# Attention probabilities turned by 32x32 squares for three units of four, with a new order of softmax on ScalarE and VectorE

## The chip, the cores and the metric

The kernel runs on the 8 NeuronCores of one Trainium2 chip (two dies of four cores). Each core takes 8 of 64 batch entries, and the cores do not speak to each other. The time is device microseconds of the slowest core for one launch. PE is TensorE, ACT is ScalarE, DVE is VectorE, POOL is GpSimd, and SP is SyncE, whose queue issues every DMA here.

## The reference

The input x is (64, 128, 128) and the context (64, 77, 96), all in float32. Two transformer blocks follow each other. Each one computes

```python
x = cross_attention(layer_norm(x), layer_norm(x), Wq1, Wk1, Wv1, Wo1, bo1) + x   # self, 128 keys
x = cross_attention(layer_norm(x), context,       Wq2, Wk2, Wv2, Wo2, bo2) + x   # cross, 77 keys
x = (h * gelu(gate)) @ Wff2 + bff2 + x        # h, gate: halves of layer_norm(x) @ Wff1 + bff1
```

with 16 heads of 64, so that the inner width is 1024, and softmax(q k^T / 8) v in each head.

## The kernel before, in words

One program with a queue for each engine is written by hand. All engines loop over the same STEPS, and the order of their instructions inside a step is the order of the statements in each engine's loop. Semaphores join them. A layer has 73 steps (PERIOD): 32 of self-attention, 32 of cross-attention (UNITS each), and the feed-forward stage, whose first steps overlap the last attention work. A *unit* is 4 heads (HG) of one batch; a batch has 4 units (UPB), numbered q = 0 to 3.

Scores are made without q and k: for each head the product of its query and key weights (item "p", a_hi and a_lo) is multiplied by the keys (item "w", w_hi and w_lo), and make_scores multiplies the normalised rows by it. Many products are done as three matmuls of rounded parts (`three`, L558 to L562): ACT writes the rounded part hi of an item from PSUM (item_hi, L795 to L827), then DVE writes the rest lo (item_lo, L870 to L914), and this frees the item's PSUM bank, of which there are three in a ring. "v" items are values and need DVE only. "x" items are normalised rows turned by PE. Plan puts items on steps: of each step one item is `first`, the others are `rest`, and x items are mostly `late`.

For unit k of step S: PE makes scores at S (L664), DVE takes the negated maximum at S (L976), ACT takes the exponentials with their row sums at S+1 (EXP_LAG, L849, L829 to L838), DVE takes the reciprocal at S+1 (L997 to L1001), after the maximum of unit k+1, and POOL multiplies by it at S+1 (L547). The probabilities are turned at S+3 (T_LAG): for q = 0 by squares, for q = 1 to 3 by four PE transposes into tr_ps (turn_probs, L686 to L696), which ACT copies to pt (copy_turned, L840).

By squares means that DVE turns each 32x32 block (turn_squares, L949), SP stores the result in DRAM (turns, L435), waits for it, and fetches it back block row by block row (pt_sq, L441), which puts the blocks in their turned places. The unit's probabilities are then ready for the value product. move_squares (L428) does this once for each batch.

For q = 3, PE weighs the values at S+4 (weigh_values, L698, 32 matmuls into two ot_ps banks, the halves of the heads), ACT and DVE copy one half each (copy_weighed, L389), and PE projects at S+5 (project, L720), in cross-attention its second half at S+6. DVE adds the residual (L922) and takes row statistics. PE's scores of unit k need the exponentials of unit k-2 (L673), since there are two sc_ps banks.

On ACT a step is: exponentials of S-1, hi of the first item, copy of pt, copy of ot, hi of the late items of S-1 and of the rest items. On DVE: maximum of S, lo of the first item, reciprocal of S-1, squares of S-3, copy of ot, lo of the rest items, residual and statistics. SP issues weight loads at fixed steps (L447 to L471) ahead of the squares of the same step.

Of the kernel before, what the change touches and what calls it, by code (L numbers as in the profile page):

```python
# [12 lines left out]
P = 128  # L13
# [3 lines left out]
HG = 4  # L17
UPB = HEADS // HG
BY_SQUARES = 1
BY_PE = UPB - BY_SQUARES  # L20
LAYERS = 2
# [9 lines left out]
EXP_LAG, T_LAG, PV_LAG, Y_LAG = 1, 3, 4, 5  # L31
# [17 lines left out]
CROSS_W_AT = ([-7] + 4 * [-6] + [-4] + 3 * [-3] + 3 * [-2] + 2 * [-1] + 2 * [1],  # L49
              [2, 3, 4, 4, 5, 5, 6, 7, 8, 8, 9, 9, 10, 11, 12, 13])  # L50
# [23 lines left out]
class Plan:  # L74
# [13 lines left out]
    def __init__(self):  # L88
# [10 lines left out]
        for L in range(LAYERS):  # L99
# [28 lines left out]
            self.rows(cross + 6, L, 1, 1)  # L128
# [70 lines left out]
def in_two_steps(n, b):  # L199

    return n == 1 and b < B - 1
# [23 lines left out]
def block_kernel(nc, x_in, ctx_in, wqk, wv, wo, bo, par, w1, w2, turns, out):  # L225
# [20 lines left out]
    with ctx:  # L246
# [39 lines left out]
        sq = sb("sq", [P, SQUARES, BY_SQUARES * HG, SQUARE])  # L286
        pt_sq = sb("pt_sq", [P, SQUARES, BY_SQUARES * HG, SQUARE])
# [43 lines left out]
        turned, pt_s, squares_turned, stored, moved = sem("turned"), sem("pt_s"), sem("squares_turned"), sem("stored"), sem("moved")  # L331
# [26 lines left out]
        def wait_probs_free(engine, k):  # L358

            if k % UPB < BY_SQUARES:  # L360
                engine.wait_ge(squares_turned, k // UPB * BY_SQUARES + k % UPB + 1)
            else:
                engine.wait_ge(turned, turned_by_pe(k))

# [33 lines left out]
        def _(sp):  # L398
# [3 lines left out]

            def load_wv(L, n):
                sp.dma_start(raw_v[0:PHASES[n].E, :], wv[n][L]).then_inc(raw_v_in, 16)
# [23 lines left out]
            def move_squares(L, n, b):  # L428

                ab = att_batch(L, n, b)  # L430
                sp.wait_ge(squares_turned, (ab + 1) * BY_SQUARES)
                squares = PHASES[n].squares
                if ab:
                    sp.wait_ge(moved, moved_by(ab - 1))
                sp.dma_start(turns[:, 0:squares], sq[:, 0:squares].rearrange("p j h c -> p j (h c)")).then_inc(stored, 16)  # L435
                sp.wait_ge(stored, 16 * (ab + 1))
                if ab:
                    sp.wait_ge(pv, 2 * ab)
                for j in range(squares):
                    rows = min(SQUARE, (PHASES[n].J - j * SQUARE + 15) // 16 * 16)  # L440
                    sp.dma_start(pt_sq[j * SQUARE:j * SQUARE + rows].rearrange("c i h x -> c i (h x)"),  # L441
                                 turns[:, j].rearrange("(i c) x -> c i x", i=SQUARES)[0:rows]).then_inc(moved, 16)

            for S in STEPS:
                L, T = divmod(S, PERIOD)
                if L < LAYERS and S >= 0:
                    if T == 0:  # L447
                        sp.wait_ge(item_made, done("p", L, 0, 1, 1))
                        load_raw(L, 1, 0)
                        load_raw(L, 1, 1)  # L450
                    if T == 2:
# [4 lines left out]
                    if T == 3 and L:  # L456
                        sp.wait_ge(y_half, 2 * att_batch(L, 0, 0))
                        load_wo(L, 1)
                    if T == 28:
                        sp.wait_ge(item_made, done("p", L, 1, 1, 1))  # L460
                        sp.dma_start(raw_f, w1[L]).then_inc(f1_in, 16)
                    if T == 28 and L + 1 < LAYERS:
                        splits_done(("wv", L, 1, 1))
                        load_wv(L + 1, 0)
                    if T == UNITS + 12 and L + 1 < LAYERS:
                        sp.wait_ge(y_half, 2 * att_batch(L, 1, 0))
                        load_wo(L + 1, 0)
                    if T == UNITS + 19 and L + 1 < LAYERS:
                        splits_done(("f1", L, 0, 1))
                        load_raw(L + 1, 0, 0)  # L470
                        load_raw(L + 1, 0, 1)  # L471
# [13 lines left out]
        def _(pool):  # L485
# [31 lines left out]
            def split(what, L, n, half):  # L517
# [9 lines left out]
                if what == "f1":  # L527
                    src, hi, lo = raw_f[:, cols], f1_hi[:, cols], f1_lo[:, cols]
                    pool.wait_ge(f1_in, 16 * (L + 1))
# [10 lines left out]
            for S in STEPS:  # L540
                unit = unit_at(S - EXP_LAG)
# [15 lines left out]
        def _(pe):  # L557
# [41 lines left out]
            def item(it):  # L599
# [8 lines left out]
                if kind == "p":  # L608
                    _, L, n, r, odd = it
                    pe.wait_ge(raw_in[r], 16 * (2 * L + n + 1))  # L610
# [87 lines left out]
            def weigh_values(L, n, b, q, k):  # L698
# [10 lines left out]
                pe.wait_ge(item_out, done("v", L, n, b, 1))  # L709
                for half in range(2):  # L710
                    if half == 0:
                        pe.wait_ge(moved, moved_by(ab))
                    for h in range(half * HEADS // 2, (half + 1) * HEADS // 2):
                        u, t, col = h // HG, h % HG, h % (HEADS // 2) // 2 * P
                        turned_h = pt_sq[0:J, :, h, :] if u < BY_SQUARES else pt[0:J, u - BY_SQUARES, t * P:(t + 1) * P]
# [4 lines left out]
            def project(L, n, b, q, k, halves=range(2)):  # L720
                ab = att_batch(L, n, b)
                if b == 0:
                    pe.wait_ge(wo_in, 16 * (2 * L + n + 1))
# [70 lines left out]
        def _(act):  # L794
# [74 lines left out]
        def _(dve):  # L869
# [79 lines left out]
            def turn_squares(L, n, b, q, k):  # L949

                ab, squares = att_batch(L, n, b), PHASES[n].squares
                dve.wait_ge(probs_normed, k + 1)
                if q == 0 and ab:
                    dve.wait_ge(stored, 16 * ab)
                nc.vector.transpose(sq[:, 0:squares, HG * q:HG * (q + 1), :].rearrange("p j t c -> p t j c"),
# [14 lines left out]
            for S in STEPS:  # L970
                closing = S % PERIOD == CLOSING and S > 0
                unit = unit_at(S)
# [24 lines left out]
                unit = unit_at(S - EXP_LAG)  # L997
# [95 lines left out]
```

## Time and profile before

| | |
|---|---|
| median of 3 runs | 435.31 us (435.17 to 435.97) |
| the profiled execution | 434.61 us |
| its span on the slowest core | 432.8 us (431.4 to 432.8 over the cores) |
| granted TensorE clock | 0.999 to 1.000 on all cores |
| busy: PE, DVE, ACT, POOL | 420.8, 313.7, 333.0, 171.1 us |
| DMA | 25.98 MB, mean 60 GB/s |

The span goes from a core's first to its last instruction; what lies around it is 1.8 us here. Busy time of PE counts the pipelined end of each matmul, so that a next matmul can start before the one ahead of it has ended by the record. The distance between starts tells what a matmul holds of the engine.

### The profile page before, as it was taken

What the parts mean: (1) busy time and instruction counts of PE and PEld (TensorE: products, weight loads), DVE (VectorE), ACT (ScalarE), POOL (GpSimd) and SP (SyncE); (2) the same over time, 40 slices, a digit from 0 to 9 for tenths busy, and PEclk for the clock granted to TensorE, in tenths of its full rate; (3) what the DMA queues carried; (4) which work ended last, traced back from release to release, by engine and by line L of the source; (5) the groups of instructions that cost most, each with busy time, mean ns of one, the idle gap of its engine ahead of it and who ended that gap; (6) DMA issues with size and microseconds to landing.
All of it is one profiled execution on the core that took longest, in us unless ns stands there. A gap on an engine that the chain in (4) does not pass through costs nothing.

```text
span 432.8 us, 10613 instructions; the slowest of 8 cores (431.4 to 432.8 us)
## 1 busy us (share of the span) xinstructions
PE 420.8 (97%) x3574; PEld 377.8 (87%) x3574; DVE 313.7 (72%) x780; ACT 333.0 (77%) x1343; POOL 171.1 (40%) x220
## 2 busy tenths in 40 slices
PE   7989999999999999999999999999999999999997
PEld 7878888888997998888988889898899898898897
DVE  2978777797767866865779876869776777676554
ACT  2787887888887888886367978788898788889722
POOL 2546553424232754531222546434433332635220
PEclk9999999999999999999999999999999999999999
DMA  7932011110410134110022111110131111111101
GB/s 194 243 116 63 32 27 48 50 52 29 142 46 17 41 95 144 39 53 17 0 86 87 48 51 51 48 48 28 27 97 51 35 35 37 35 52 50 35 3 48
DMA packets 24374, 25.98 MB, mean 60 GB/s; under 512 B 3648, under 2 KB 19520, under 8 KB 24320
## 3 DMA queue, kind: packets, MB, share of 16 engines
q1 hardware_dynamic: 24320, 25.30, 19.7%
q8 instruction: 29, 0.48, 0.5%
q14 instruction: 25, 0.20, 0.2%
HBM read 17.42 MB, written 7.86 MB: 58 GB/s over the span
## 4 chain that ended last, share of the span: by engine, by line
PE 86%; DVE 5%; DMA 3%; ACT 3%; issue 1%; SPq 1%; POOL 1%; DVEq 0%
PE ot_ps L716 14%; PE ot_ps L728 13%; PE it_ps L560 9%; PE tr_ps L695 9%; PE it_ps L562 8%; PE it_ps L561 8%; PE sc_ps L560 7%; PE sc_ps L561 6%; PE sc_ps L562 6%; PE tr_ps L743 2%; DMA x<-in_x 2%; PE ot_ps L743 2%; PE it_ps L618 1%; ACT probs L835 1%; PE it_ps L580 1%
## 5 line engine op out<-in xcount | busy, mean ns | idle before, releaser
L547 POOL TENSOR_TENSOR probs<-probs,rrec 128x308 f32<-128x308 f32 (+1 forms) x128 | 111.5, 871 | 193.6 <-DVE rrec L1001 193.3
L835 ACT ACTIVATE probs<-sc_ps,nmax 128x128 f32<-128x128 f32 (+1 forms) x512 | 170.8, 355 | 2.5 <-DVE nmax L977 2.1
L835 ACT ACTIVATION_READ_ACCUMULATOR probs<-sc_ps,nmax 128x1 f32 x512 | 109.4, 214 | 0.0
L886 DVE TENSOR_TENSOR w_lo<-it_ps,w_hi 128x312 fp32r<-128x312 f32 (+1 forms) x128 | 73.7, 583 | 34.0 <-ACT w_hi L809 32.6
L809 ACT CAST w_hi<-it_ps 128x312 fp32r<-128x312 f32 (+1 forms) x128 | 64.8, 510 | 29.4 <-PE it_ps L562 26.4
L977 DVE TENSOR_REDUCE nmax<-sc_ps 128x4 f32<-128x308 f32 (+1 forms) x128 | 73.3, 573 | 10.2 <-PE sc_ps L562 9.5
L846 ACT COPY pt<-tr_ps 128x512 f32<-128x512 f32 (+1 forms) x96 | 56.9, 593 | 18.3 <-PE tr_ps L695 17.3
L728 PE MATMUL ot_ps<-wo_sb,ot 128*128 128x128 f32 x512 | 64.7, 275 | 0.0
L728 PEld LDWEIGHTS ot_ps<-wo_sb,ot 128*128 128x128 f32 x512 | 60.8, 192 | 0.0
L695 PE MATMUL tr_ps<-ident,probs 128*128 128x128 f32 (+1 forms) x384 | 57.7, 272 | 0.0
L560 PE MATMUL sc_ps<-w_hi,xt_hi 128*128 128x312 f32 (+1 forms) x128 | 51.5, 402 | 2.3 <-ACT probs L835 2.3
L695 PEld LDWEIGHTS tr_ps<-ident,probs 128*128 128x128 f32 (+1 forms) x384 | 47.7, 143 | 4.9
L716 PE MATMUL ot_ps<-pt,v_sb 128*64 128x128 f32 (+1 forms) x768 | 47.4, 273 | 0.0
L895 DVE COPY v_sb<-it_ps 128x512 f32<-128x512 f32 (+1 forms) x64 | 42.7, 677 | 4.7 <-PE it_ps L562 3.3
L561 PE MATMUL sc_ps<-w_lo,xt_hi 128*128 128x312 f32 (+1 forms) x128 | 45.0, 351 | 0.0
L562 PE MATMUL sc_ps<-w_hi,xt_lo 128*128 128x312 f32 (+1 forms) x128 | 44.8, 350 | 0.0
L716 PEld LDWEIGHTS ot_ps<-pt,v_sb 128*64 128x64 f32 (+1 forms) x768 | 43.1, 137 | 0.0
L560 PE MATMUL it_ps<-xt_hi,a_hi 128*128 128x256 f32 x128 | 38.0, 297 | 2.1 <-DVE xt_lo L919 1.4
L562 PE MATMUL it_ps<-xt_hi,a_lo 128*128 128x256 f32 x128 | 36.1, 282 | 0.0
L561 PE MATMUL it_ps<-xt_lo,a_hi 128*128 128x256 f32 x128 | 36.0, 282 | 0.0
L560 PEld LDWEIGHTS sc_ps<-w_hi,xt_hi 128*128 128x128 f32 x128 | 24.1, 189 | 9.7 <-ACT probs L835 3.7
L394 ACT COPY ot<-ot_ps 128x512 f32<-128x512 f32 x32 | 18.7, 585 | 14.7 <-PE ot_ps L716 14.7
(100 smaller groups left out, 772.7 us busy)
## 6 DMA issues: line engine op xcount, KB each, us to landing
pt_sq<-turns SPq DMA_DIRECT2D x96, 64.0 KB, 2.0
turns<-sq SPq DMA_DIRECT2D x16, 256.0 KB, 2.0
turns<-sq SPq DMA_DIRECT2D x16, 192.0 KB, 1.9
raw<-in_wqk SPq DMA_DIRECT2D x4, 512.0 KB, 5.8
wo_sb<-in_wo SPq DMA_DIRECT2D x4, 512.0 KB, 8.0
raw<-in_wqk SPq DMA_DIRECT2D x4, 448.0 KB, 8.8
hid<-in_wv SPq DMA_DIRECT2D x2, 512.0 KB, 6.8
raw<-in_w SPq DMA_DIRECT2D x2, 512.0 KB, 4.6
```

The costliest lines, as they stand in the source:

```text
L547: nc.gpsimd.tensor_tensor(pr, pr, rrec[:, k % PRING, :].unsqueeze(2).to_broadcast([P, HG, J]), ALU.mult).then_inc(probs_normed, 1)
L560: nc.tensor.matmul(out_, l_hi, r_hi, start=True, stop=False)
L561: nc.tensor.matmul(out_, l_hi, r_lo, start=False, stop=False)
L562: return nc.tensor.matmul(out_, l_lo, r_hi, start=False, stop=True)
L695: ins = nc.tensor.transpose(tr_ps[0:J, t * P:(t + 1) * P], probs[:, k % PRING, t, 0:J], ident[:])
L716: ins = nc.tensor.matmul(ot_ps[half][DH * (h % 2):DH * (h % 2) + DH, col:col + P], v_sb[0:J, ab % VRING, h * DH:(h + 1) * DH], turned_h, s ...
L728: ins = nc.tensor.matmul(y_ps[:, 0:P], ot[:, half, ch, :], wo_sb[:, n, c, :], start=(c == 0), stop=(c == CHUNKS - 1))
L809: nc.scalar.copy(w_hi[:, w_slot(g), cols], src[:, 0:ph.HI * ph.GJ]).then_inc(item_hi_s, 1)
L835: ins = nc.scalar.activation(probs[:, k % PRING, t, 0:ph.J], sc_ps[k % 2][:, t * ph.JP:t * ph.JP + ph.J], ACT.Exp, bias=nmax[:, k % PRING, ...
L846: nc.scalar.copy(pt[0:J, q - BY_SQUARES, :], tr_ps[0:J, :]).then_inc(pt_s, 1)
L886: nc.vector.tensor_tensor(w_lo[:, w_slot(g), cols], src[:, 0:ph.HI * ph.GJ], w_hi[:, w_slot(g), cols].bitcast(F32), ALU.subtract).then_inc ...
L977: nc.vector.tensor_reduce(nmax[:, k % PRING, :], sc_ps[k % 2][:, 0:HG * ph.JP].rearrange("p (h j) -> p h j", h=HG)[:, :, 0:ph.J], AX.X, AL ...
```

## The change

BY_SQUARES becomes 3: the units q = 0, 1, 2 of a batch are turned by squares and only q = 3 by PE. Each unit is stored and fetched on its own, with a semaphore for each q, and sq is a ring of two. Squares are turned at S+2 and PE still turns at S+3. ACT takes the exponentials in the unit's own step, after the hi of the late and first items; the late x items move ahead of the first. DVE's step begins with squares of S-2, reciprocal of S-1, then the maximum. POOL multiplies at S+1 as before. w items, the second rows of cross-attention (two steps later) and v items of cross-attention get other steps. Weight loads inside the loop are cut in halves and spread over steps. All batches but the last of each attention are projected in two steps. weigh_values waits for each half's v item and squares on its own.

```diff
-BY_SQUARES = 1
+BY_SQUARES = 3
+SQ_RING = 2
-EXP_LAG, T_LAG, PV_LAG, Y_LAG = 1, 3, 4, 5
+RECIP_LAG, SQUARES_LAG, T_LAG, PV_LAG, Y_LAG = 1, 2, 3, 4, 5
-CROSS_W_AT = ([-7] + 4 * [-6] + [-4] + 3 * [-3] + 3 * [-2] + 2 * [-1] + 2 * [1],
-              [2, 3, 4, 4, 5, 5, 6, 7, 8, 8, 9, 9, 10, 11, 12, 13])
+SELF_W_AT = {1: (0, 0, 2, 1, 2, 1, 1, 1), 2: (0, 0, 3, 1, 2, 1, 1, 0), 3: (0, 0, 3, 1, 2, 1, 0, 1)}
+CROSS_W_AT = (2 * [-7] + 3 * [-6] + 3 * [-4] + 3 * [-3] + 2 * [-2] + [-1] + 2 * [1],
+              [2, 2, 4, 5, 5, 6, 6, 7, 9, 9, 10, 10, 12, 13, 14, 17])
-                for s, count in enumerate((0, 0, 3, 1, 0, 1, 2, 1)):
+                for s, count in enumerate(SELF_W_AT[g]):
-            self.rows(cross + 6, L, 1, 1)
+            self.rows(cross + 8, L, 1, 1)
-                        late = 1 if n else half if b % 2 else 0
-                        self.put(base + n * UNITS + b * UPB + 1 + late, ("v", L, n, b, half))
+                        self.put(base + n * UNITS + b * UPB + (2 * half if n else 1 + half * (b % 2)), ("v", L, n, b, half))
 def in_two_steps(n, b):
-    return n == 1 and b < B - 1
+    return b < B - 1
@@ SP
+            def store_squares(L, n, b, q, k):
+                squares, m = PHASES[n].squares, squares_no(k)
+                sp.wait_ge(squares_turned, m + 1)
+                if k >= UPB:
+                    sp.wait_ge(moved[q], moved_by(k // UPB - 1))
+                sp.dma_start(turns[q, :, 0:squares], sq[:, m % SQ_RING, 0:squares]).then_inc(stored[q], 16)
+            def fetch_squares(L, n, b, q, k):
+                squares, j_rows = PHASES[n].squares, PHASES[n].J
+                sp.wait_ge(stored[q], 16 * (k // UPB + 1))
+                if k >= UPB:
+                    sp.wait_ge(pv, 2 * att_batch(L, n, b))
+                for j in range(squares):
...
+            RAW_PARTS_AT = (UNITS + 20, UNITS + 21, UNITS + 24, UNITS + 25)
...
-                unit = unit_at(S - T_LAG)
-                if unit and unit[3] == BY_SQUARES - 1:
-                    move_squares(*unit[:3])
+                unit = unit_at(S - SQUARES_LAG)
+                if unit and unit[3] < BY_SQUARES:
+                    L, n, b, q, k = unit
+                    store_squares(*unit)
+                    if q:
+                        fetch_squares(L, n, b, q - 1, k - 1)
+                    if q == BY_SQUARES - 1:
+                        fetch_squares(*unit)
@@ PE, weigh_values
-                pe.wait_ge(item_out, done("v", L, n, b, 1))
                 for half in range(2):
-                    if half == 0:
-                        pe.wait_ge(moved, moved_by(ab))
+                    pe.wait_ge(item_out, done("v", L, n, b, half))
+                    for u in (2 * half, 2 * half + 1):
+                        if u < BY_SQUARES:
+                            pe.wait_ge(moved[u], moved_by(ab))
@@ ACT
             for S in STEPS:
-                unit = unit_at(S - EXP_LAG)
+                for it in plan.late.get(S - 1, []) + plan.first.get(S, []):
+                    item_hi(it)
+                unit = unit_at(S)
                 if unit:
                     exponentials(*unit)
-                for it in plan.first.get(S, ()):
-                    item_hi(it)
...
-                late = plan.late.get(S - 1, []) + plan.rest.get(S, [])
...
-                for it in late:
+                for it in plan.rest.get(S, ()):
                     item_hi(it)
@@ DVE
             for S in STEPS:
                 closing = S % PERIOD == CLOSING and S > 0
+                unit = unit_at(S - SQUARES_LAG)
+                if unit and unit[3] < BY_SQUARES:
+                    turn_squares(*unit)
+                unit = unit_at(S - RECIP_LAG)
+                if unit:
+                    k = unit[4]
+                    dve.wait_ge(exps, k + 1)
+                    nc.vector.reciprocal(rrec[:, k % PRING, :], rsum[:, k % PRING, :]).then_inc(recips, 1)
                 unit = unit_at(S)
...
-                unit = unit_at(S - EXP_LAG)
-                if unit:
-                    k = unit[4]
-                    dve.wait_ge(exps, k + 1)
-                    nc.vector.reciprocal(rrec[:, k % PRING, :], rsum[:, k % PRING, :]).then_inc(recips, 1)
-                unit = unit_at(S - T_LAG)
-                if unit and unit[3] < BY_SQUARES:
-                    turn_squares(*unit)
```

## Rows read from the trace of the kernel before

**Rows 1.** The page, busy time by engine and the granted clock in 40 slices.

```profile
PE 420.8 (97%) x3574; PEld 377.8 (87%) x3574; DVE 313.7 (72%) x780; ACT 333.0 (77%) x1343; POOL 171.1 (40%) x220
...
PEclk9999999999999999999999999999999999999999
```

**Rows 2.** The page, the chain that ended last, by engine and by line.

```profile
PE 86%; DVE 5%; DMA 3%; ACT 3%; issue 1%; SPq 1%; POOL 1%; DVEq 0%
PE ot_ps L716 14%; PE ot_ps L728 13%; PE it_ps L560 9%; PE tr_ps L695 9%; PE it_ps L562 8%; PE it_ps L561 8%; PE sc_ps L560 7%; PE sc_ps L561 6%; PE sc_ps L562 6%; PE tr_ps L743 2%; DMA x<-in_x 2%; PE ot_ps L743 2%; PE it_ps L618 1%; ACT probs L835 1%; PE it_ps L580 1%
```

**Rows 3.** The waits of all engines: who waited for whom, us in total, times, longest.

```profile
ACT probs L835 <- DVE nmax L977: 2.1, 5, 0.6
...
PE ot_ps L716 <- DMA pt_sq<-turns: 0.5, 1, 0.5
```

**Rows 4.** DVE's timeline: maxima of units 8, 16, 24, 32, 48, 63, and reciprocals (start, duration).

```profile
40.57 0.68 DVE L977 TENSOR_REDUCE nmax<-sc_ps 128x4 f32<-128x512 f32 x1
...
65.29 0.69 DVE L977 TENSOR_REDUCE nmax<-sc_ps 128x4 f32<-128x512 f32 x1
...
92.46 0.68 DVE L977 TENSOR_REDUCE nmax<-sc_ps 128x4 f32<-128x512 f32 x1
...
118.11 0.47 DVE L977 TENSOR_REDUCE nmax<-sc_ps 128x4 f32<-128x308 f32 x1
119.12 0.18 DVE L1001 RECIPROCAL rrec<-rsum 128x4 f32<-128x4 f32 x1 [0.54 <-ACT probs L835]
...
160.67 0.48 DVE L977 TENSOR_REDUCE nmax<-sc_ps 128x4 f32<-128x308 f32 x1
...
179.92 0.17 DVE L1001 RECIPROCAL rrec<-rsum 128x4 f32<-128x4 f32 x1
180.00 0.45 DVE L977 TENSOR_REDUCE nmax<-sc_ps 128x4 f32<-128x308 f32 x1
...
192.08 0.47 DVE L977 TENSOR_REDUCE nmax<-sc_ps 128x4 f32<-128x308 f32 x1
```

**Rows 5.** PE's timeline, one group of four transposes and the matmul after it.

```profile
71.28 0.60 PE L695 MATMUL tr_ps<-ident,probs 128*128 128x128 f32 x4
71.64 0.36 PE L560 MATMUL it_ps<-xt_hi,a_hi 128*128 128x256 f32 x1
```

**Rows 6.** The groups by line: busy us, mean ns of one, then idle time before them.

```profile
L846 ACT COPY pt<-tr_ps 128x512 f32<-128x512 f32 (+1 forms) x96 | 56.9, 593 | 18.3 <-PE tr_ps L695 17.3
...
L695 PE MATMUL tr_ps<-ident,probs 128*128 128x128 f32 (+1 forms) x384 | 57.7, 272 | 0.0
...
L955 DVE STREAM_TRANSPOSE sq<-probs 128x512 f32<-128x512 f32 (+1 forms) x32 | 19.8, 618 | 0.0
```

**Rows 7.** ACT's timeline, first and last parts of one unit's exponentials in self-attention.

```profile
57.10 0.38 ACT L835 ACTIVATE probs<-sc_ps,nmax 128x128 f32<-128x128 f32 x1
...
58.39 0.24 ACT L835 ACTIVATION_READ_ACCUMULATOR probs<-sc_ps,nmax 128x1 f32 x1
58.69 0.59 ACT L809 CAST w_hi<-it_ps 128x512 fp32r<-128x512 f32 x1
```

**Rows 8.** ACT's timeline, an exponential that waited for its maximum.

```profile
66.01 0.37 ACT L835 ACTIVATE probs<-sc_ps,nmax 128x128 f32<-128x128 f32 x1 [0.25 <-DVE nmax L977]
```

**Rows 9.** ACT's timeline, the same parts of one unit in cross-attention.

```profile
126.74 0.33 ACT L835 ACTIVATE probs<-sc_ps,nmax 128x77 f32<-128x77 f32 x1
...
127.86 0.22 ACT L835 ACTIVATION_READ_ACCUMULATOR probs<-sc_ps,nmax 128x1 f32 x1
```

**Rows 10.** ACT's timeline, hi of two w items in a row.

```profile
72.64 1.30 ACT L809 CAST w_hi<-it_ps 128x512 fp32r<-128x512 f32 x2
```

**Rows 11.** DVE's timeline, lo of the same two items.

```profile
73.25 1.41 DVE L886 TENSOR_TENSOR w_lo<-it_ps,w_hi 128x512 fp32r<-128x512 f32 x2 [0.38 <-ACT w_hi L809]
```

**Rows 12.** DMA issues of the page: count, KB each, median us from issue to landing.

```profile
pt_sq<-turns SPq DMA_DIRECT2D x96, 64.0 KB, 2.0
turns<-sq SPq DMA_DIRECT2D x16, 256.0 KB, 2.0
turns<-sq SPq DMA_DIRECT2D x16, 192.0 KB, 1.9
```

**Rows 13.** SP's timeline, a store of squares and its four fetches.

```profile
91.28 0.34 SPq L435 DMA_DIRECT2D turns<-sq  x1
93.58 1.73 SPq L441 DMA_DIRECT2D pt_sq<-turns  x4
```

More of the change, by code:

```diff
@@ L285, in block_kernel @@
         pt = sb("pt", [P, BY_PE, HG * P])
-        sq = sb("sq", [P, SQUARES, BY_SQUARES * HG, SQUARE])
-        pt_sq = sb("pt_sq", [P, SQUARES, BY_SQUARES * HG, SQUARE])
+        sq = sb("sq", [P, SQ_RING, SQUARES, HG * SQUARE])
+        pt_sq = sb("pt_sq", [P, BY_SQUARES, SQUARES, HG * SQUARE])
         ot = sb("ot", [P, 2, CHUNKS // 2, P])
@@ L330, in block_kernel @@
         scores, nmax_s, exps, recips, probs_normed = sem("scores"), sem("nmax_s"), sem("exps"), sem("recips"), sem("probs_normed")
-        turned, pt_s, squares_turned, stored, moved = sem("turned"), sem("pt_s"), sem("squares_turned"), sem("stored"), sem("moved")
+        turned, pt_s, squares_turned = sem("turned"), sem("pt_s"), sem("squares_turned")
+        stored, moved = ([sem(f"{what}{i}") for i in range(BY_SQUARES)] for what in ("stored", "moved"))
         pv, y_half = sem("pv"), sem("y_half")
@@ L401, in load_raw, with load_raw_part, load_wo_part, load_w1_part @@
                 sp.dma_start(raw[:, half * cols:(half + 1) * cols], wqk[n][L, half]).then_inc(raw_in[half], 16)
+            def load_raw_part(L, n, half, part):
+                cols = CHUNKS // 2 * (P + PHASES[n].E)
+                start, stop = part * cols // 2, (part + 1) * cols // 2
+                sp.dma_start(raw[:, half * cols + start:half * cols + stop], wqk[n][L, half, :, start:stop]).then_inc(raw_in[half], 16)
+            def load_wo_part(L, n, part):
+                cols = slice(part * CHUNKS * P // 2, (part + 1) * CHUNKS * P // 2)
+                sp.dma_start(wo_sb[:, n].rearrange("p c n -> p (c n)")[:, cols], wo[L, n, :, cols]).then_inc(wo_in, 16)
+            def load_w1_part(L, part):
+                cols = slice(part * FF, (part + 1) * FF)
+                sp.dma_start(raw_f[:, cols], w1[L, :, cols]).then_inc(f1_in, 16)
             def load_wv(L, n):
@@ L427, in _ @@
             load_wo(0, 1)
[L428 to L438, printed above, removed]
+            def store_squares(L, n, b, q, k):
[9 more added lines that the diff above has]
+                    sp.wait_ge(pv, 2 * att_batch(L, n, b))
                 for j in range(squares):
-                    rows = min(SQUARE, (PHASES[n].J - j * SQUARE + 15) // 16 * 16)
-                    sp.dma_start(pt_sq[j * SQUARE:j * SQUARE + rows].rearrange("c i h x -> c i (h x)"),
-                                 turns[:, j].rearrange("(i c) x -> c i x", i=SQUARES)[0:rows]).then_inc(moved, 16)
+                    rows = min(SQUARE, (j_rows - j * SQUARE + 15) // 16 * 16)
+                    sp.dma_start(pt_sq[j * SQUARE:j * SQUARE + rows, q],
+                                 turns[q, :, j].rearrange("(i c) x -> c i x", i=SQUARES)[0:rows]).then_inc(moved[q], 16)
+            RAW_PARTS_AT = (UNITS + 20, UNITS + 21, UNITS + 24, UNITS + 25)
             for S in STEPS:
@@ L446, in _ @@
                 if L < LAYERS and S >= 0:
[L447 to L451, printed above, removed]
+                    if T in (0, 1):
+                        if T == 0:
+                            sp.wait_ge(item_made, done("p", L, 0, 1, 1))
+                        load_raw_part(L, 1, T, 0)
+                        load_raw_part(L, 1, T, 1)
+                    if T == 4:
                         splits_done(("wv", L, 0, 1))
@@ L949, in turn_squares @@
             def turn_squares(L, n, b, q, k):
-                ab, squares = att_batch(L, n, b), PHASES[n].squares
+                squares, m = PHASES[n].squares, squares_no(k)
                 dve.wait_ge(probs_normed, k + 1)
-                if q == 0 and ab:
-                    dve.wait_ge(stored, 16 * ab)
-                nc.vector.transpose(sq[:, 0:squares, HG * q:HG * (q + 1), :].rearrange("p j t c -> p t j c"),
+                if m >= SQ_RING:
+                    before, times = (m - SQ_RING) % BY_SQUARES, (m - SQ_RING) // BY_SQUARES + 1
+                    dve.wait_ge(stored[before], 16 * times)
+                nc.vector.transpose(sq[:, m % SQ_RING, 0:squares].rearrange("p j (t c) -> p t j c", c=SQUARE),
                                     probs[:, k % PRING, :, 0:squares * SQUARE].rearrange("p t (j c) -> p t j c", c=SQUARE)
@@ L1086 @@
     aps = {k: nc.dram_tensor("in_" + k, v.shape, mybir.dt.from_np(v.dtype), kind="ExternalInput").ap() for k, v in maps[0].items()}
[L1087 removed]
+    turns = nc.dram_tensor("turns", (BY_SQUARES, P, SQUARES, HG * SQUARE), F32, kind="Internal").ap()
     y = nc.dram_tensor("out_y", maps[0]["x"].shape, F32, kind="ExternalOutput").ap()
```

38 lines of the change are left out of this document (20 added, 18 removed).

## The prediction

> **What bounds the kernel now.** I read the page from the top: busy shares, then the chain that ended last, then the waits, then the timelines of one step on PE, ACT and DVE.
>
> PE is busy 97% of the span, DVE 72%, at a granted clock of full speed (the 2.4 GHz level) in every slice [rows 1]; the chain that ended last runs over PE for 86% [rows 2]. ACT waited for a maximum (nmax, L977) five times, 2.1 us in all, and PE once, 0.5 us, for the squares' round trip through DRAM [rows 3]. So today nothing but PE's own work sets the pace. The reader should see why: ACT turns scores into exponentials one step after the maximum was taken (L849), so DVE's maximum of step S runs beside ACT's exponentials of step S-1, and neither ever stands behind the other.
>
> The starts of the maxima are a clock for the steps: 8 steps of self-attention take 65.29 - 40.57 = 24.7 us, the last 8 of them (where the w items of cross-attention are made) 118.11 - 92.46 = 25.7 us, the first 16 of cross-attention 160.67 - 118.11 = 42.6 us and the next 15 take 192.08 - 160.67 = 31.4 us [rows 4]. Layer 1 repeats the pattern.
>
> **Part 1: transposes leave PE.** Two of four units of each of 32 batches go from PE to squares: 64 units x 4 transposes. One group of four holds PE from 71.28 to 71.64, 0.36 us [rows 5]; the profile's busy time would give 57.7 us / 96 = 0.60 us per group [rows 6], but that counts the pipelined tail beside the next matmul, so I take 0.36 to 0.43 (the chain puts 9% of the span on 96 groups, 0.41 each, [rows 2]). 64 groups give 23 to 27 us of PE. ACT loses 64 copies of about 0.59 us, DVE gains 64 stream transposes of 0.62 us [rows 6]: 40 us on top of 314, 354 in all, still below the span. If PE stayed the bound, this would be the whole result: about -25 us, and 24.7 us per 8 self steps would become 24.7 - 4 x 0.36 = 23.3.
>
> **Part 2: the order of ACT and DVE.** ACT now runs, in step S: hi of the first item, exponentials of S (no longer S-1), copy of pt, copy of ot, hi of the other items. DVE runs: squares of S-2, reciprocal of S-1, maximum of S, lo of the first item, copy of ot, lo of the other items, residual. The reciprocal of S-1 waits for the exponentials of S-1, the maximum of S stands behind it in DVE's queue, and the exponentials of S wait for that maximum. That is a closed loop with one turn per step, which the old order did not have. Its price from rows:
> - self: first exponential 57.10 to the end of the last accumulator read 58.63, 1.53 us [rows 7]; the reciprocal starts 0.04 later (119.12 after a read that ended near 119.08) and the maximum 0.08 after it (179.92, 180.00) [rows 4]; the maximum takes 0.69 (65.29), and ACT starts 0.03 to 0.05 after it (66.01) [rows 4, 8]. Sum 2.39 us.
> - cross: exponentials 126.74 to 128.08, 1.34 us [rows 9], maximum 0.46 (180.00) [rows 4]; sum with the same handoffs 1.98 us.
> PE's share of a step after part 1 is 23.3 / 8 = 2.9 us in self-attention, so there the bare loop is covered. In the 15 late cross steps it is 31.4 / 15 = 2.09 before and about 2.09 - 0.2 = 1.9 after: the loop takes over, and nearly all of the gain is gone there.
>
> **Part 3: items inside the loop.** A w item that is not the first of its step now sits between exponentials and reciprocal: ACT makes its hi only after the exponentials, DVE its lo after that, and both stand ahead of the next reciprocal. hi costs 0.59 to its end (the cast at 58.69) [rows 7], a pair of hi 1.30 [rows 10], lo 0.69 with the next instruction 0.6 later, a pair of lo 1.41 [rows 11]. Before, the same pair ran beside the next exponentials.
>
> I lay out the 8 steps of an ordinary self group (w items 0,0,3,1,2,1,1,0), each as maximum to maximum, with 0.6 per DVE instruction of 512 columns, 0.5 per ACT copy, 0.53 for residual and statistics:
> - s0: bare loop, 2.4.
> - s1: DVE's own work is longer than the exponentials: maximum, two v copies, xt_lo, residual, squares, 3.4.
> - s2, three w: 1.38 exponentials, 0.48 copy of pt, 0.59 hi, 0.04, two lo 1.22, squares 0.6, reciprocal 0.09, maximum and handoff 0.74: 5.1.
> - s3: 2.5. s4, two w: 2.39 + hi and lo, 3.5. s5: maximum, lo, v, residual, squares, 3.0. s6: 2.6. s7: 2.4.
> Sum 24.9 us against 24.7 now: the loop alone eats PE's whole saving. It is a floor, because PE waits in it as well: ot of half 0 and pt are copied by ACT behind the exponentials, so project in s4 and weigh_values in s7 wait for them. Following the three queues through two such groups, PE stands about 1 to 1.6 us at each of two or three places, and the group repeats every 27.0 us. So +0.2 to +2.3 per group, six groups (three per layer): +1 to +14 us.
>
> Last 8 self steps: w items 2,3 at -7,-6, the second pair of products at -5, then 3,3,2,1. By the same rule the steps are 2.5, 5.4, 4.6, 4.5, 3.5, 5.2, 4.8, 2.4 = 32.8; the queues followed give 32.2 (PE waits over 3 us for a bank that a late lo frees, before the products). Against 25.7: +6.5 to +7.1, twice: +13 to +14 us.
>
> First 16 cross steps: 1.98 each, 3.7 where two w items stand (1, 5, 9), 4.2 where a v item and the pt copy are added (2, 6, 10), up to 2.4 otherwise: 44.5 against 42.6, up to 2 us more with PE's waits: +2 to +4, twice: +4 to +8 us. The next 15: 29.9 against 31.4, -1.5 to 0, twice: -3 to 0 us.
>
> Sum +15 to +36. Edits with one answer: projecting self batches in two steps adds a switch between number types for PE but takes one wait away, +-1 us; rows two steps later and v items moved, nothing, as they stay ahead of their readers; SQ_RING of 2 makes the turn of a unit wait for the store two units back, issued two steps earlier and landed in 2.0 us [rows 12], so nothing; the two feed-forward stages, the head and the tail lose no transposes, 0.
>
> **Part 4: the round trip.** Each batch now issues 3 stores and 3 fetches. SP spends 0.34 us on a store and 1.73 us on four fetches [rows 13]: 6.2 us per self batch, 4.8 in cross (three fetches), below 12 and 8 us. The third unit is tightest: turned at the head of step 4b+4, 0.5 us, store 2.0, issues 0.85, landing 2.0 [rows 12]: 5.4 us, against three steps of 1.98 plus the scores and the first half's values, 1.4: 7.3. Slack 2 us in cross, over 4 in self. Nothing, while landings stay near 2 us; traffic grows from 26 MB by some 27 MB: 64 units more, each 256 KB out and as much back, a quarter less in cross [rows 12]. Loads in halves put half as much ahead of a store, good for a microsecond or two around four places at most.
>
> The Trainium skill (DMA: Bandwidth & Descriptors, "Latency and other measured facts") gives HBM access as 0.2 us on average and 2 us at high load. Rows 12 show only the light case; by that rule two landings could cost 4 us more per batch, which is the second rival below.
>
> Working against its own time: the profiled execution was 434.6 us with a span of 432.8; the median 435.3 lies 0.7 above it. Of +15 to +36 I take +24, a little below the middle, since the hand-followed queues assume every wait ends as late as it can. 435.3 + 24 = 459 us.
>
> **The rivals.**
> - A, on the other side: the loop is covered because DVE and ACT find their items ready and the extra items rarely fall behind the exponentials. Then self-attention keeps its 1.44 us per 8 steps (8 groups, -11.5) and the early cross steps 0.2 us each (32 steps, -6.5), while the late ones are pinned at 1.98: 417 us; with no loop at all, 410. For it: the wait rows of ACT for maxima are nearly empty now [rows 3], DVE idles 28% [rows 1]. Against it: they are empty because of the order that is removed. It decides if the three-w step is under 3.5 us.
> - B: the round trip becomes late, 2 us in each of the 16 cross batches on top of A: 417 + 32 = 449. For it: doubled traffic and PE's one wait [rows 3]; against: 2 us of slack, landings of 2.0 us [rows 12].
> - C: loss and gain cancel, 435.
> - Longer waits on PE may also let the granted clock fall to the 1.2 GHz level for a while; no row here shows it (full speed throughout, [rows 1]), it only lengthens the range upward.
>
> **How the numbers follow.** Forecast 0.57, A 0.29, B 0.10, C 0.04. Faster by over 0.2% (about what a measurement of this kernel can tell from no change) 0.29, same 0.04, slower 0.67. The forecast's own range is 447 to 474; the range takes in most of A, from 415, and reaches 476.
>
> **What would show it.** Right: ACT's wait for nmax (L977's successor) grows from 2 us to tens of us; DVE waits for exponentials at the reciprocal; PE's busy share falls under 90% with waits for pt, ot and item banks; the last 8 self steps take over 30 us; late cross steps sit at 1.98 us or more. Wrong: 8 self steps in 23.3 us, or PE at 97% again, or waits of weigh_values for pt_sq.

## The result, and the profile after

The changed kernel takes 512.98 us (509.19 to 513.5), the kernel before 435.39 us beside it: ratio 1.176, 95% interval 1.170 to 1.182. Forecast was 459 us, 415 to 476. The direction was right, the size was not: +78 us against +24, and above the 476 us at which the range ends. Each time below is the median of those runs of a kernel in which no die was held back by a lower granted clock than the other's; with both orders undone these are two runs of four.

The page of the kernel after: busy time by engine, the chain by engine and by line, and the granted clock, as in [rows 1, 2].

```profile
span 507.4 us, 10495 instructions; the slowest of 8 cores (503.7 to 507.4 us)
...
PE 429.7 (85%) x3318; PEld 371.4 (73%) x3318; DVE 340.5 (67%) x844; ACT 301.2 (59%) x1279; POOL 172.9 (34%) x220
...
PEclk9999999988979979798999999998899997987899
...
PE 33%; DVE 24%; ACT 23%; issue 10%; DMA 6%; SPq 2%; POOL 1%; DVEq 0%; ACTq 0%
```

No engine is the bound any more: the chain runs from engine to engine, with PE holding 33% of it instead of 86%. The waits say where it passes, as in [rows 3] (who waited for whom, us in total, times, longest):

```profile
ACT probs L867 <- DVE nmax L1017: 103.7, 96, 3.2
DVE w_lo L917 <- ACT w_hi L841: 63.2, 53, 2.0
...
DVE ot L400 <- PE ot_ps L748: 34.3, 19, 3.6
PE ot_ps L748 <- ACT pt L878: 31.1, 24, 1.9
...
PE ot_ps L760 <- ACT ot L400: 17.4, 14, 1.9
DVE rrec L1011 <- ACT probs L867: 15.8, 25, 1.1
...
PE ot_ps L748 <- DMA pt_sq<-turns: 3.4, 3, 1.8
```

ACT's wait for maxima went from 2.1 us to 103.7 us. The maxima of units 8, 16, 24, 32, 48 and 63 of layer 0 answer to [rows 4]:

```profile
46.20 0.65 DVE L1017 TENSOR_REDUCE nmax<-sc_ps 128x4 f32<-128x512 f32 x1
...
72.90 0.66 DVE L1017 TENSOR_REDUCE nmax<-sc_ps 128x4 f32<-128x512 f32 x1
...
102.73 0.65 DVE L1017 TENSOR_REDUCE nmax<-sc_ps 128x4 f32<-128x512 f32 x1
...
136.70 0.45 DVE L1017 TENSOR_REDUCE nmax<-sc_ps 128x4 f32<-128x308 f32 x1
...
191.46 0.44 DVE L1017 TENSOR_REDUCE nmax<-sc_ps 128x4 f32<-128x308 f32 x1
...
229.44 0.45 DVE L1017 TENSOR_REDUCE nmax<-sc_ps 128x4 f32<-128x308 f32 x1
```

Read in both layers and both traces, from maximum to maximum, the 74.6 us between the spans (507.4 - 432.8) lie so:

| units of a layer | forecast, both layers | measured |
|---|---|---|
| 0 to 24 | +1 to +14 | +20.4 |
| 24 to 32 | +13 to +14 | +16.6 |
| 32 to 48 (cross) | +4 to +8 | +21.5 |
| 48 to 63 (cross) | -3 to 0 | +13.6 |
| head, feed-forward, tail | 0 | +2.5 |

In self-attention an ordinary group took 72.90 - 46.20 = 26.7 us, where the queues followed gave 27.0; the next one took 29.8, after 27.2 before. Most of the error is in cross-attention. DVE's timeline there, one batch (start, duration, what ended the idle time before):

```profile
216.13 0.48 DVE L1017 TENSOR_REDUCE nmax<-sc_ps 128x4 f32<-128x308 f32 x1
...
218.11 0.45 DVE L1017 TENSOR_REDUCE nmax<-sc_ps 128x4 f32<-128x308 f32 x1
...
220.05 0.45 DVE L1017 TENSOR_REDUCE nmax<-sc_ps 128x4 f32<-128x308 f32 x1
222.45 0.69 DVE L400 COPY ot<-ot_ps 128x512 f32<-128x512 f32 x1 [1.95 <-PE ot_ps L748]
223.06 0.57 DVE L987 STREAM_TRANSPOSE sq<-probs 128x384 f32<-128x384 f32 x1
223.55 0.13 DVE L1011 RECIPROCAL rrec<-rsum 128x4 f32<-128x4 f32 x1
223.61 0.44 DVE L1017 TENSOR_REDUCE nmax<-sc_ps 128x4 f32<-128x308 f32 x1
```

and of PE and ACT, the value product and the pt copy it waited for:

```profile
220.44 1.53 PE L748 MATMUL ot_ps<-pt_sq,v_sb 77*64 77x128 f32 x24 [1.43 <-ACT pt L878]
221.80 0.61 PE L748 MATMUL ot_ps<-pt,v_sb 77*64 77x128 f32 x8
```

```profile
218.59 0.33 ACT L867 ACTIVATE probs<-sc_ps,nmax 128x77 f32<-128x77 f32 x1 [0.61 <-DVE nmax L1017]
...
219.81 0.58 ACT L878 COPY pt<-tr_ps 77x512 f32<-77x512 f32 x1
```

Steps of 1.98 and 1.94 us are the bare loop of the prediction (1.98). The fourth step is 3.56 us: exponentials of S-1, pt copy, value product, DVE's ot copy, squares, reciprocal, maximum form one chain over two steps, 1.34 + 0.6 + 1.9 + 0.1 + 0.6 + 0.5 + 0.09 + 0.5 = 5.6 us against the 4.0 of two bare loops. It shows where the step ahead is short: on this core the steps from unit 47 to 48, 51 to 52 and 59 to 60 take 3.41, 3.55 and 3.56 us in layer 0. From 55 to 56 it is 6.32 us, at half the clock. From 43 to 44 it is 1.94, behind a step of 4.16 us that covers the chain.

In the first 16 cross steps the six with items laid out at 3.7 and 4.2 us took 23.8 us against 23.7. The other ten were laid out at 20.8 us and took 31.0 in layer 0 and 28.0 in layer 1. Two of them show causes other than the chain. From unit 36 to 37 it is 3.6 to 4.4 us where the clock was full, with PE busy for 3.6 to 4.0 of it; this step took 4.87 us in the kernel before and was laid out at 2.4 at most. From unit 44 to 45 the same work takes 4.58 us on core 3 and 2.97 us on core 0; busy time of PE, PEld, DVE, ACT and POOL, then the granted clock (0.50 and 1.00), DMA share and GB/s:

```profile
178.66:183.24 4.58, 4.17 (x15) 3.72 (x16) 1.71 (x6) 1.91 (x10) 0.70 (x1) 0.50 0.58 158
```

```profile
176.56:179.53 2.97, 2.58 (x18) 2.37 (x19) 1.62 (x5) 1.90 (x10) 0.70 (x1) 1.00 0.66 166
```

Eight cores and two layers give this stretch of 16 steps sixteen times: the three that kept the full clock took 49.6 to 50.1 us, the others, at 0.84 to 0.93, took 51.3 to 54.8.

### The profile page after: what moved, and what is told of

Read it like the earlier page. It is cut to its first block, busy times and chain, and to the rows that moved or that the text cites. A ratio compares the mean times of both kernels' runs of the same rounds, so it can differ in the third digit from the quotient of the medians.

```text
span 507.4 us, 10495 instructions; the slowest of 8 cores (503.7 to 507.4 us)
## 1 busy us (share of the span) xinstructions
PE 429.7 (85%) x3318; PEld 371.4 (73%) x3318; DVE 340.5 (67%) x844; ACT 301.2 (59%) x1279; POOL 172.9 (34%) x220
## 4 chain that ended last, share of the span: by engine, by line
PE 33%; DVE 24%; ACT 23%; issue 10%; DMA 6%; SPq 2%; POOL 1%; DVEq 0%; ACTq 0%
ACT probs L867 16%; PE ot_ps L748 8%; PE ot_ps L760 8%; DVE nmax L1017 6%; DVE sq L987 6%; ACT w_hi L841 3%; DVE v_sb L926 3%; DMA turns<-sq 3%; DVE w_lo L917 3%; PE it_ps L591 3%; ACT pt L878 2%; PE it_ps L592 2%; PE it_ps L593 2%; PE sc_ps L591 2%; DMA pt_sq<-turns 2%
## 5 line engine op out<-in xcount | busy, mean ns | idle before, releaser
L867 ACT ACTIVATE probs<-sc_ps,nmax 128x128 f32<-128x128 f32 (+1 forms) x512 | 170.7, 347 | 104.7 <-DVE nmax L1017 103.7
L867 ACT ACTIVATION_READ_ACCUMULATOR probs<-sc_ps,nmax 128x1 f32 x512 | 104.8, 205 | 0.0
L760 PE MATMUL ot_ps<-wo_sb,ot 128*128 128x128 f32 x512 | 73.8, 292 | 17.4 <-ACT ot L400 17.4
L760 PEld LDWEIGHTS ot_ps<-wo_sb,ot 128*128 128x128 f32 x512 | 70.0, 207 | 25.1 <-ACT ot L400 19.2
L748 PE MATMUL ot_ps<-pt_sq,v_sb 128*64 128x128 f32 (+1 forms) x768 | 54.5, 293 | 34.6 <-ACT pt L878 31.1
L748 PEld LDWEIGHTS ot_ps<-pt_sq,v_sb 128*64 128x64 f32 (+1 forms) x768 | 44.8, 145 | 44.1 <-ACT pt L878 38.5
L1017 DVE TENSOR_REDUCE nmax<-sc_ps 128x4 f32<-128x308 f32 (+1 forms) x128 | 70.8, 553 | 2.4 <-PE sc_ps L593 2.3
L987 DVE STREAM_TRANSPOSE sq<-probs 128x512 f32<-128x512 f32 (+1 forms) x96 | 60.4, 629 | 0.1
L400 DVE COPY ot<-ot_ps 128x512 f32<-128x512 f32 x32 | 21.9, 684 | 34.3 <-PE ot_ps L748 34.3
L591 PEld LDWEIGHTS it_ps<-xt_hi,a_hi 128*128 128x128 f32 x128 | 24.1, 188 | 10.4 <-DVE w_lo L917 5.1
L1011 DVE RECIPROCAL rrec<-rsum 128x4 f32<-128x4 f32 x128 | 19.1, 149 | 15.8 <-ACT probs L867 15.8
```

The source lines that it names most:

```text
L591: nc.tensor.matmul(out_, l_hi, r_hi, start=True, stop=False)
L748: ins = nc.tensor.matmul(ot_ps[half][DH * (h % 2):DH * (h % 2) + DH, col:col + P], v_sb[0:J, ab % VRING, h * DH:(h + 1) * DH], turned_h, s ...
L760: ins = nc.tensor.matmul(y_ps[:, 0:P], ot[:, half, ch, :], wo_sb[:, n, c, :], start=(c == 0), stop=(c == CHUNKS - 1))
L867: ins = nc.scalar.activation(probs[:, k % PRING, t, 0:ph.J], sc_ps[k % 2][:, t * ph.JP:t * ph.JP + ph.J], ACT.Exp, bias=nmax[:, k % PRING, ...
L987: nc.vector.transpose(sq[:, m % SQ_RING, 0:squares].rearrange("p j (t c) -> p t j c", c=SQUARE), probs[:, k % PRING, :, 0:squares * SQUARE ...
L1017: nc.vector.tensor_reduce(nmax[:, k % PRING, :], sc_ps[k % 2][:, 0:HG * ph.JP].rearrange("p (h j) -> p h j", h=HG)[:, :, 0:ph.J], AX.X, AL ...
```

## The experiments

Three rounds on one chip each, beside runs of the kernel before (434.6 to 435.4 us). First what belongs to which order. The cuts of code are shortened to the order of the calls.

**DVE's order undone.** In the changed kernel:

```diff
 for S in STEPS:   # DVE
-    turn_squares(S-2); reciprocal(S-1)
     maximum(S); lo of the first item; rows_lo
+    reciprocal(S-1); turn_squares(S-2)
     copy_weighed(half 1)
```

> The changed kernel, with DVE's squares of S-2 and reciprocal of S-1 put back behind the maximum of S (before the copy of ot). ACT keeps the exponentials in their own step. Theory 1 (the reciprocal ahead of the maximum closes a loop with the exponentials, and this loop is the cost): most of the 78 us come back, 430 to 450 us, and ACT's wait for maxima falls from 104 us to under 30. Rival (the place of the exponentials on ACT is the cost: pt and ot copies and the hi of rest items stand behind the exponentials of the same step, and DVE's ot copy and lo of rest items stand ahead of the next maximum): only the squares and the reciprocal leave a chain that stays closed, so about 0.6 us in each of some 60 steps: 475 to 490 us.

Measured 481.7 us, ratio 1.107 (1.099 to 1.115), ACT's wait for maxima 80.7 us. 31 of 78 us come back, which is the rival's forecast. Theory 1, as it was put, gets no support: with the reciprocal out of the way, ACT still stands for DVE's maximum, which stands behind lo of rest items and the ot copy. But the edit moves the squares' turn back as well, and PE's wait for pt_sq rises from 3.4 to 17.3 us, so the 31 us are what is left after that loss. The reciprocal was not moved by itself under ACT's new order.

**Both orders undone.** As above, and on ACT:

```diff
 for S in STEPS:   # ACT
-    hi of late (S-1) and first items; exponentials(S)
+    exponentials(S-1); hi of the first item
     copy_turned; copy_weighed(half 0)
-    hi of rest items
+    hi of late (S-1) and rest items
```

> The changed kernel with both orders of before: ACT takes the exponentials of S-1 in step S ahead of the first item's hi, late items' hi go back behind the copies, and DVE's reciprocal and squares stand behind the maximum. Three units by squares, halved loads, two-step projection and the moved items stay. If the orders are the whole loss, PE is the bound again, with 64 groups of transposes fewer: 410 to 418 us, PE busy 96% or more and full clock. If the squares' round trip or DVE's added 40 us cost anything of their own, it lies above 425, with PE waiting for pt_sq or w_lo.

Measured 450.1 us (447.1 and 453.1), ratio 1.032 (1.021 to 1.043). If PE were the bound with the transposes of part 1 gone, it would be at most 435 - 23 = 412 us, so 38 us are left: a second cause, hidden behind the first. PE now waits for the squares' round trip, on the profiled core

```profile
PE ot_ps L748 <- DMA pt_sq<-turns: 23.9, 19, 3.6
```

and on the others between 21.8 and 27.8 us, against 0.9 to 3.7 us in the changed kernel, which is slow enough to hide it.

**The orders alone**, on the kernel before (one unit by squares, its own item table): the same two blocks edited the other way round.

> The kernel before (one unit by squares, whole loads, its own table of items) with nothing but the new orders on ACT and DVE; the squares' turn stays at S-3 but moves to the head of DVE's step. If the orders are the loss: 480 to 515 us, late cross steps in the pattern of three steps near 2 us and one of 3 us or more. If it takes the squares' extra work on DVE to close the chains: under 460 us.

Measured 492.3 us, ratio 1.129 (1.124 to 1.133). The orders cost 57 us with nothing else changed, and without a single transpose moved. Its late cross steps run 1.94, 2.65, 2.80, 2.25 us: together 9.6 us for a batch and close to the changed kernel's 1.94 + 1.98 + 1.94 + 3.56 = 9.4, but without the one long step that was expected.

**Opening the value product's chain.** First the pt copy ahead of the exponentials:

```diff
     hi of late and first items
+    copy_turned(S-3)
     exponentials(S)
-    copy_turned(S-3)
```

> The changed kernel with one move: ACT copies the turned unit (pt) ahead of the exponentials of the step, not behind them. The value product of step S then no longer waits for the exponentials of S-1. If the chain exponentials, pt copy, value product, ot copy, squares, reciprocal, maximum is what makes the fourth step of a batch long (3.55 us in late cross steps, worked out 1.34 + 0.6 + 1.9 + 0.1 + 0.6 + 0.5 + 0.09 + 0.5 = 5.6 for two steps), that step shrinks by about 1.3 us in each of 32 batches: 465 to 480 us. If not, within 5 us of 513.

Measured 488.6 us, ratio 1.122 (1.113 to 1.130): 24 us back, less than forecast. In layer 1 the fourth steps fall as expected, from 3.4 to 5.5 us to 1.9 to 2.3 on every core, and the last 15 cross steps take 32.6 us (units 48 and 63 below) where the changed kernel takes 37.3 to 40.2:

```profile
425.27 0.44 DVE L1017 TENSOR_REDUCE nmax<-sc_ps 128x4 f32<-128x308 f32 x1
...
457.82 0.45 DVE L1017 TENSOR_REDUCE nmax<-sc_ps 128x4 f32<-128x308 f32 x1
```

So with the chain over the pt copy 5 to 8 us go there. The clock is full there too, where it was 0.83 to 0.91, and has its part in this. In layer 0 less comes back: the same steps take 35.0 to 39.4 us, after 37.3 to 40.3, and PE waits for pt_sq in them. PE's wait for pt fell from 31.1 to 1.9 us, and its wait for ACT's ot copy, which still stands behind the exponentials, rose:

```profile
PE ot_ps L760 <- ACT ot L400: 28.1, 20, 2.7
```

**DVE's ot copy a step later**, behind the next maximum:

```diff
-    unit = unit_at(S - PV_LAG)        # DVE's copy_weighed
+    unit = unit_at(S - PV_LAG - 1)
```

> The changed kernel with one move: DVE copies its half of ot one step later, so behind the next maximum and not ahead of it. This opens the chain exponentials, pt copy, value product, ot copy, squares, reciprocal, maximum at another link than the run that moved the pt copy. If that chain is the missing term of the prediction, the fourth step of a late cross batch falls from 3.55 us to about 2, 25 us in all over cross-attention and a few more in self-attention: 480 to 490 us. If the loss only moves (project then waits for the copy), over 500 us.

Measured 508.4 us, ratio 1.167 (1.161 to 1.173): the loss moves. DVE no longer waits for the value product at its copy, but the next scores stand behind the value product on PE, and DVE's maximum waits for them:

```profile
DVE nmax L1017 <- PE sc_ps L593: 11.2, 14, 1.9
```

(2.3 us in the changed kernel).

**Both moves together.**

> The changed kernel with both moves together: pt copied ahead of ACT's exponentials, and DVE's copy of ot a step later. Each alone left another link closed: with pt first the projection waited for ACT's ot copy, with DVE's copy later the value product still waited for pt and held the next scores behind it. If the chain through the value product is a sum of links, both together give more than the 23 us and 5 us of the single moves: 475 to 482 us, and late cross steps near 2.1 us each. The chains through the rest items' hi and lo stay. If DVE's copy only postpones the projection, no better than the 490 us of pt first.

Measured 490.2 us, ratio 1.128 (1.123 to 1.133): the same as the pt copy first alone. The link at DVE's copy was not the one that counted, so the moves do not add. What is left sits on ACT: the ot copy (29.1 us of PE's waits) and hi of rest items (55.5 us of DVE's waits) behind the exponentials.

**ACT's order alone undone**, the fourth corner: DVE keeps squares and reciprocal ahead of the maximum.

> The changed kernel with ACT's old order alone (exponentials of S-1 in step S), DVE keeps squares and reciprocal ahead of the maximum. It is the fourth corner beside the changed kernel (513), DVE's old order alone (484) and both old (453). The reciprocal of S-1 now waits for exponentials that ACT starts in the same step S, and the maximum of S stands behind it, so the loop of the prediction is still closed, but hi of rest items and the copies stand between exponentials of S-1 and S and no longer wait for the maximum: 465 to 490 us. If the closed loop mattered less than the place on ACT, under 460.

Measured 437.2 us, ratio 1.0045 (1.0013 to 1.0077). This is what decides (DVE's order is the place of both squares and reciprocal):

| | DVE new | DVE old |
|---|---|---|
| ACT new | 513.0 | 481.7 |
| ACT old | 437.2 | 450.1 |

76 of the 78 us go with ACT's order alone, and the reciprocal ahead of the maximum is still there. DVE's timeline of that run, late cross steps of layer 1:

```profile
397.50 0.18 DVE L1011 RECIPROCAL rrec<-rsum 128x4 f32<-128x4 f32 x1 [0.20 <-ACT probs L867]
397.59 0.45 DVE L1017 TENSOR_REDUCE nmax<-sc_ps 128x4 f32<-128x308 f32 x1
...
399.44 0.18 DVE L1011 RECIPROCAL rrec<-rsum 128x4 f32<-128x4 f32 x1 [0.38 <-ACT probs L867]
399.54 0.45 DVE L1017 TENSOR_REDUCE nmax<-sc_ps 128x4 f32<-128x308 f32 x1
...
401.38 0.18 DVE L1011 RECIPROCAL rrec<-rsum 128x4 f32<-128x4 f32 x1 [0.32 <-ACT probs L867]
401.48 0.45 DVE L1017 TENSOR_REDUCE nmax<-sc_ps 128x4 f32<-128x308 f32 x1
402.12 0.69 DVE L400 COPY ot<-ot_ps 128x512 f32<-128x512 f32 x1 [0.19 <-PE ot_ps L748]
```

The closed loop is there, bare, at 1.94 us a step, and the value product's step is no longer than the others. The last 15 cross steps of layer 1 take 30.8 us on every core, against 31.4 in the kernel before. So the loop's price is small; what costs is the work that ACT's new order puts inside it.

In layer 0 the same 15 steps take 36.3 to 39.8 us. The profiled core, layer 0 and then layer 1, and below them the stores of squares from 163 to 202 us and from 378 to 410 us (count, KB each, us from issue to landing):

```profile
163.23:201.79 38.56, 33.58 (x252) 28.59 (x250) 25.71 (x74) 24.45 (x129) 14.75 (x20) 0.88 0.48 127
378.44:409.25 30.81, 30.28 (x276) 26.16 (x276) 25.41 (x73) 24.81 (x130) 14.73 (x20) 1.00 0.44 136
```

```profile
turns<-sq SPq DMA_DIRECT2D x10, 192.0 KB, 3.3
```

```profile
turns<-sq SPq DMA_DIRECT2D x12, 192.0 KB, 1.9
```

The traffic is the same, 127 and 136 GB/s. What differs is the queue: in layer 0 SP also issues the weight loads of layer 1 there (raw, four of 256 KB, and two for wo_sb ahead of them), in layer 1 none. In all of cross-attention PE's wait for pt_sq is 5.8 to 12.2 us over the cores in layer 0 and 0.2 to 0.9 us in layer 1. This points to the loads ahead of the trip as what makes it late; no run moved them alone.

Then the round trip, all on the run with both orders old.

**Two units by squares** (`BY_SQUARES = 2`), and **one** (`BY_SQUARES = 1`).

> The run with both old orders, but two units of four by squares instead of three. The third unit, whose round trip has the fewest steps left before the value product, is back on PE: 32 more groups of transposes, some 12 us of PE. If the round trip through DRAM of the last unit is what holds the three-unit version at 453 us (PE waited 24 us for pt_sq there), the wait falls below 5 us and the time lies at 420 to 428 us, under the kernel before. If something else of the change (moved items, halved loads, two-step projection) costs, it stays above 435.

> The same with one unit by squares, as in the kernel before: what is left of the change are the moved w, v and rows items, halved loads, the projection in two steps and the squares' turn one step earlier. If these parts are free: 433 to 438 us. If they cost, above 440, and the excess is theirs.

Measured 425.2 us, ratio 0.976 (0.972 to 0.981), with a wait for pt_sq of 4.5 us; and 430.8 us, ratio 0.991 (0.987 to 0.994). So moved items, halved loads, two-step projection and squares turned a step earlier are together no cost but some 4 us of gain, the second unit's squares gain 6 us more, and the third one's trip gives back more than its transposes save.

**A quarter of the trip.** After the first batch only block row 0 is stored and fetched; the other block rows keep the first batch's probabilities, so this kernel leaves that part of the work out:

```diff
-    squares = PHASES[n].squares
+    squares = 1 if k >= UPB else SQUARES      # in store_squares and fetch_squares; moved_by to match
```

> The run with both old orders and three units by squares, but after the first batch only the first of four (three) block rows of a unit is stored and fetched. The other keys' probabilities are those of the first batch, so this part of the computation is left out. The trip has one fetch to issue instead of four (1.3 us less of SP's time per unit) and a quarter of the bytes. If the trip is what holds it at 453 us: 412 to 422 us, no wait for pt_sq, and granted clock near 1. If DVE's added transposes hold it: 440 us or more.

Measured 418.1 us, ratio 0.959 (0.953 to 0.965). 32 of the 38 us go with the trip. The wait for pt_sq fell from 21.8 to 27.8 us to 4.4 to 7.0 over the cores, which is some 20 us, and the granted clock rose from 0.943 to 0.981 to 0.988 to 0.992, which can be part of the other 12. The same three turns per batch are still on DVE, so DVE's added 40 us cost no more than the rest: 6 us above 412, or 10 to 14 if part 1 is taken off the 430.8 us of one unit by squares, waits for pt_sq included.

**The trip started earlier**, with the turn of squares at the head of DVE's step, ahead of the maximum, for three units and for two.

> Both old orders, three units by squares (453 us), but the turn of squares of S-2 at the head of DVE's step, ahead of the maximum and not behind the reciprocal. The store leaves some 1 us earlier, against a round trip that is late by 24 us in some 20 value products. If the trip's start counts: 440 to 447 us. If the turn now waits at the head of DVE's queue for POOL's product (done 0.9 us after the reciprocal of the step before) and holds the maximum, no gain: 450 us or more.

> The two-unit version (425 us) with the turn of squares at the head of DVE's step. Its trips are late by 4.5 us only, so 422 to 426 us: the same within the interval, or 1 to 3 us better.

Measured 438.4 us, ratio 1.010 (1.006 to 1.014), against 450.1; and 423.5 us, ratio 0.974 (0.971 to 0.977), against 425.2. The first shows that DVE's new order has its use: squares at the head are worth 10 to 12 us (the ratios' intervals leave 5 to 15) when three units go by squares. It also matches ACT's old order alone (437.2), which differs from it only in the reciprocal's place: ahead of or behind the maximum, it makes 1 us, which the intervals do not tell from nothing. The last is the fastest version that leaves nothing out, 11 us under the kernel before; its 1.7 us under 425.2 lie within the intervals too.

## Why the prediction missed

- **Direction and place:** right. It named ACT's wait for maxima, waits for pt, ot and item banks, PE's share under 90% and over 30 us for the last eight self steps (34.0).
- **Part 1** (PE loses 23 to 27 us of transposes): right in direction, not shown in size. From one unit by squares to two the time falls by 5.7 us (430.8 to 425.2), or 7.4 with the squares at the head, where half of part 1 is 12 to 13. From one to three with the shortened trip it falls by 12.7 us (430.8 to 418.1), with 7.0 us of waits for pt_sq left. Some 4 of the 17 us under the kernel before come from the rest of the change.
- **Part 2, the loop's length:** right, 1.98 us forecast and 1.94 to 1.98 measured. **Its blame:** in part wrong. The prediction had the loop closed by the reciprocal ahead of the maximum. The four corners show that this costs almost nothing unless ACT's exponentials stand in their own step, and that with them there, reciprocal and squares behind the maximum give back 31 of 78 us only.
- **Part 3, self-attention:** right in mechanism. 26.7 us per ordinary group (27.0 by hand); the first 24 units came to +20.4 us, above the +14 of the upper end, because the first 8 units were charged like the others although they took only 23.3 us before and take 29.3 now: +12 us in the two layers, and +8.5 for the other four groups, which were given up to +9.3. The last 8 took 34.0 us where 32.2 to 32.8 were laid out, at a granted clock of 0.91.
- **Part 3, cross-attention, the step that failed:** the prediction counted w items in the loop, and for the late steps the bare loop alone, "-1.5 to 0". The chain over pt copy, value product and ot copy, which it saw in s3, s4 and s7 of self-attention, was left out of cross-attention. It adds 3.56 - 1.98 = 1.6 us to a step where it shows, and moving the pt copy took 5 to 8 us off the last 15 steps of layer 1. In the first 16 steps "up to 2.4 otherwise" failed by 7 to 10 us a layer: PE's own 3.6 to 4.0 us in the step from unit 36 to 37, the half clock from 44 to 45, and the chain. Cross-attention missed its range by 21.5 - 8 + 13.6 = 27 us. How these divide the 27 was not measured.
- **The discount:** 24 was taken from +15 to +36 because following queues was held to overstate the waits. The measured +78 gives no ground for it.
- **The clock** was named and put at nothing but a longer range. In cross-attention of the profiled core it was 0.88, 0.91, 0.93 and 0.87 in the four stretches (first 16 and last 15 steps of each layer), and in the first 16 steps that goes with 1 to 5 us a layer.
- **Part 4:** "nothing, while landings stay near 2 us" held in the changed kernel (0.9 to 3.7 us of waits for pt_sq) only because the rest was slow. Landings are 2.3 us for a 256 KB store and 2.2 us for a fetch in the median, and yet, once the orders are repaired, the trip costs some 32 us. The slack of 2 us was reckoned in steps of 1.98 us and with exponentials in their own step; with them a step later there is none. "Good for a microsecond or two" for the weight loads was too low as well, going by layer 0 against layer 1 of the run with ACT's order undone (a store landed after 3.3 us instead of 1.9, and 5 to 9 us more for 15 steps). The Trainium skill (DMA: Bandwidth & Descriptors, "Latency and other measured facts") gives HBM access as 2 us at high load, against 0.2 us on average. A rise of that size does not show here: the medians over the changed kernel rose by 0.2 to 0.3 us, and the most in a stretch is the 1.4 us just told.
- **Two sums** are off without effect: the last 8 self steps add up to 32.9 us, not 32.8, and rival A's 417 leaves out the 3 us that its late steps at 1.98 us would gain.

## What to carry to other kernels

When an order by hand is changed, follow each engine's queue from one instance of a step to the next and add up everything that stands between two links of the loop, for each kind of step, copies for a neighbour stage included. A loop between two engines is harmless as long as it is bare; the work stacked into it is what costs. When one loss is repaired, look again: a slower kernel hides the waits of a long round trip, and here some 30 us of it appeared only once the first 60 were gone. Such a trip also shares its queue with whatever loads are issued ahead of it.

## What was not expected of the hardware

The granted clock fell. It was at full speed throughout the kernel before, and in the changed one its mean was 0.936 to 0.953, depending on the core. Two stretches of the changed kernel, busy time of each engine and then the clock:

```profile
209.60:213.00 3.40, 3.25 (x22) 2.95 (x23) 0.87 (x2) 0.45 (x1) 0.00 (x0) 0.50 0.19 67
216.00:222.00 6.00, 4.57 (x50) 4.05 (x50) 3.73 (x12) 4.59 (x26) 3.35 (x4) 1.00 0.55 157
```

In the first the clock is at half, the 1.2 GHz level, and in the second at 2.4 GHz. It was full while PE stood 1.70 us for pt, up to 207.20 us, and fell at about 207.7 us, soon after PE had begun the value product. PE then stood another 1.04 us for pt_sq at half the clock, and the clock was full again from about 214.5 us, when PE had worked without a stop since 209.75:

```profile
209.75 1.12 PE L748 MATMUL ot_ps<-pt_sq,v_sb 77*64 77x128 f32 x8 [1.04 <-DMA pt_sq<-turns]
210.63 1.10 PE L748 MATMUL ot_ps<-pt,v_sb 77*64 77x128 f32 x8
```

Eight matmuls take 210.63 - 209.75 = 0.88 us from start to start there, against (221.80 - 220.44) / 3 = 0.45 us at the higher level. How much of the 78 us is the clock's own was not tried by an edit. It is not the cause of the 3.56 us step, which stands at full clock, but it is part of the miss: the step from unit 55 to 56 ran at 0.50 for its 6.32 us, and the one from 44 to 45 took 1.6 us more at 0.50 than at 1.00.
